# Gate projection per head with a broadcast load into the cumulative scan, 71 routed tiles, one nop per step of scatters

## The edit

Wg is loaded as 16 heads (twice, to fill 32 columns) in place of 16 copies per head; each batch's gates then stand on 32 partitions of one PSUM tile, 64 partitions in all, and tanh and the multiply-add work on 64 x 128. Each chunk of 64 gates gets a place ahead of it (TZ = 65): there the scans' second operand puts a 1 (first) or a 0 (diag), and gz holds 0. The gates go to DRAM in four stores, and a new load (gch) spreads them over each head's 16 partitions for the scan to gam. gates stands earlier on VectorE, totals later, and gated_q is done one iteration later, first on GpSimd. RT, the number of routed tiles, is 71 in place of 72. scatter has one nop for its four indirect DMAs in place of four.

```diff
+    TZ = TS + 1
+    GP = 32
-    RT = TOPK * TOK // P + E
+    RT = (TOPK * TOK + E * (P - 1)) // P
-        gam = [in_late(N) for n in range(2)]
+        gam = [in_late(NU * A * TZ).rearrange("p (u a t) -> p u a t", u=NU, t=TZ) for n in range(2)]
-        gbc = [in_late(2 * 4 * A * TS).rearrange("p (w n) -> p w n", w=2) for n in range(2)]
+        gbc = [in_late(2 * 4 * A * TZ).rearrange("p (w n) -> p w n", w=2) for n in range(2)]
-        eg = sa("eg", [P, A * NU, TS])
-        gz = sa("gz", [P, A * NU, TS])
-        g0 = sa("g0", [P, A * NU, TS])
+        eg = sa("eg", [B * GP, NU, TS])
+        gz = sa("gz", [B * GP, NU, TZ])
+        gch = [sa(f"gch{n}", [P, NU * A * TZ]) for n in range(2)]
-        gates_d = nc.dram_tensor("gate_scratch", [2, NU, GH, A * TS], F32).ap()
+        gates_d = nc.dram_tensor("gate_scratch", [2, GH, NU, A * TZ], F32).ap()
...
             def store_gates(s):
-                need(sp, S["gz_ready"], 2 * (s + 1))
+                need(sp, S["gz_ready"], s + 1)
+                need_dma(sp, gch_loaded, s - 2)
                 for w in range(2):
                     need_dma(sp, [g_loaded[n][w] for n in range(2)], s - 2, NU)
-                sp.dma_start(gates_d[s % 2].rearrange("u h n -> h u n"),
-                             gz[0:P:DH, :, :].rearrange("p (u a) t -> p u (a t)", u=NU)).then_inc(g_stored[s % 2], 16)
+                for b in range(B):
+                    for g in range(GR):
+                        own = b * GP + g * GH
+                        sp.dma_start(gates_d[s % 2].rearrange("h u (b g t) -> b g h u t", b=B, g=GR)[b, g],
+                                     gz[own:own + GH, :, :]).then_inc(g_stored[s % 2], 16)
...
             def spread_gates(s):
-                need_dma(sp, g_stored, s)
+                need_dma(sp, g_stored, s, A)
+                need(sp, S["gam_ready"], s - 1)
+                sp.dma_start(gch[s % 2][:, :], gates_d[s % 2].rearrange("h u n -> h (u n)").unsqueeze(1)
+                             .broadcast_to([GH, DH, NU * A * TZ])).then_inc(gch_loaded[s % 2], 16)
                 for w in range(2):
                     need(sp, S["decay_ready"], 2 * (s - 2) + w + 1)
                     for u in range(NU):
-                        sp.dma_start(gbc[s % 2][u * TS:(u + 1) * TS, w, :],
-                                     gates_d[s % 2, u, w * 4:(w + 1) * 4].rearrange("h n -> (h n)").unsqueeze(0)
-                                     .broadcast_to([TS, 4 * A * TS])).then_inc(g_loaded[s % 2][w], 16)
+                        sp.dma_start(gbc[s % 2][u * TS:(u + 1) * TS, w, :].rearrange("p (h n) -> p h n", h=4),
+                                     gates_d[s % 2, w * 4:(w + 1) * 4, u].unsqueeze(0)
+                                     .broadcast_to([TS, 4, A * TZ])).then_inc(g_loaded[s % 2][w], 16)
...
             def gate(s):
                 need(act, S["g_done"], s + 1)
-                need(act, S["gz_ready"], 2 * s)
-                for g in range(GR):
-                    act.activation(eg[:, :, :].rearrange("p (u b g) t -> p g b u t", u=NU, b=B)[:, g],
-                                   X2[:, g * B * P:(g + 1) * B * P].rearrange("p (b u t) -> p b u t", b=B, u=NU),
-                                   ACT.Tanh, bias=hbg[:, g:g + 1], scale=0.5).then_inc(S["eg_ready"], 1)
+                need(act, S["gz_ready"], s)
+                act.activation(free2(eg[:, :, :]), X2[0:B * GP, 0:P], ACT.Tanh, bias=hbg[:, :], scale=0.5)\
+                   .then_inc(S["eg_ready"], 1)
...
             def scatter(s):
                 need(pool, S["pos_ready"], s // BATCH + 1)
                 need(pool, S["xn2_ready"], B * (s + 1))
+                settle(pool)
                 for b in range(B):
                     for k in range(TOPK):
-                        settle(pool)
                         pool.indirect_dma_start(
...
             for i in range(FIRST, LAST):
+                on(gated_q, i - 2)
                 on(rstd_x, i)
                 on(rstd_x1, i - 3)
                 on(scatter, i - XB)
                 on(rstd_o, i - 2)
-                on(gated_q, i - 1)
                 on(residual, i - 2)
...
             def project_g(s):
                 need(pe, S["kT_ready"], s)
-                project(s, 4, X2, "g_done")
+                need(pe, S["xnT_ready"], s + 1)
+                for k in range(KC):
+                    for b in range(B):
+                        last = mm(X2[b * GP:(b + 1) * GP, 0:P], wg[:, k, :], xnT[s % 2][:, k, b * P:(b + 1) * P],
+                                  start=(k == 0), stop=(k == KC - 1))
+                last.then_inc(S["g_done"], 1)
...
             def gates(s):
-                need(dve, S["eg_ready"], GR * (s + 1))
-                need_dma(dve, g_stored, s - 1)
-                need(dve, S["gam_ready"], s)
-                V.tensor_scalar(gz[:, :, 1:TS], eg[:, :, 1:TS], 0.5, 0.5, ALU.mult, ALU.add).then_inc(S["gz_ready"], 1)
-                V.tensor_scalar(g0[:, :, 0:1], eg[:, :, 0:1], 0.5, 0.5, ALU.mult, ALU.add).then_inc(S["gz_ready"], 1)
+                need(dve, S["eg_ready"], s + 1)
+                need_dma(dve, g_stored, s - 1, A)
+                V.tensor_scalar(gz[:, :, 1:TZ], eg[:, :, :], 0.5, 0.5, ALU.mult, ALU.add).then_inc(S["gz_ready"], 1)
 
             def totals(s):
-                need(dve, S["gz_ready"], 2 * (s + 1))
+                need_dma(dve, gch_loaded, s)
                 need(dve, S["qg_ready"], NU * (s - 1))
                 need(dve, S["state_ready"], NU * (s - 1))
-                V.tensor_tensor_scan(gam[s % 2], free2(gz[:, :, :]), free2(g0[:, :, :]), 0.0, ALU.mult, ALU.add)\
+                V.tensor_tensor_scan(free3(gam[s % 2]), gch[s % 2][:, :], free2(first[:, :, :]), 0.0, ALU.mult, ALU.add)\
                  .then_inc(S["gam_ready"], 1)
...
                 on(top, i - 4)
+                on(gates, i - 1)
                 on(lambda s: weigh(s, 0), i - 2)
                 on(masked_update, i - 2)
-                on(gates, i - 1)
                 on(advance, i - 2)
...
                 on(lambda s: weigh(s, 1), i - 2)
                 on_batch(place_rows, i - 4)
-                on(totals, i - 1)
                 on(k_feature, i - 1)
...
+                on(totals, i - 1)
                 on(scan, i - 1)
```

More of the change, by code:

```diff
@@ L88, in sandwich_kernel @@
     T0 = EARLY + RT
-    assert (B, GR, KC, TOPK) == (2, 2, 2, 2) and C % 2 == 0 and HC * D == MW and RT % 2 == 0
+    assert (B, GR, KC, TOPK) == (2, 2, 2, 2) and 2 * HEADS == GP and C % 2 == 0 and HC * D == MW
     assert C * B <= 256
@@ L166, in sandwich_kernel @@
         um = in_late(NU * A * 32)
-        gbc = [in_late(2 * 4 * A * TS).rearrange("p (w n) -> p w n", w=2) for n in range(2)]
-        dec = in_late(2 * 4 * A * TS).rearrange("p (w n) -> p w n", w=2)
-        wT = sa("wT", [P, 5, KC, D])
+        gbc = [in_late(2 * 4 * A * TZ).rearrange("p (w n) -> p w n", w=2) for n in range(2)]
+        dec = in_late(2 * 4 * A * TZ).rearrange("p (w n) -> p w n", w=2)
+        wT = sa("wT", [P, 4, KC, D])
+        wg = sa("wg", [P, KC, GP])
         gw = sa("gw", [P, KC, E])
-        hbg = sa("hbg", [P, GR])
-        diag = sa("diag", [P, GH * GR, TS])
+        hbg = sa("hbg", [B * GP, 1])
+        diag = sa("diag", [P, 4 * A, TZ])
+        first = sa("first", [P, NU * A, TZ])
         later = sa("later", [P, P], BF16)
@@ L231, in sandwich_kernel @@
         CONSTANTS = 16
-        VINIT = 12
+        VINIT = 13
         w_loaded = [sem(f"w{n}_loaded") for n in range(5)]
@@ L240, in sandwich_kernel @@
         g_stored = [sem(f"g_stored{n}") for n in range(2)]
+        gch_loaded = [sem(f"gch_loaded{n}") for n in range(2)]
         g_loaded = [[sem(f"g_loaded{n}_{w}") for w in range(2)] for n in range(2)]
@@ L317, in load_weight @@
             if n == 4:
-                for g in range(GR):
-                    eng.dma_start(wraw[:, 4, g, :], Wg[g * GH:(g + 1) * GH, :].unsqueeze(1).broadcast_to([GH, DH, D]))\
-                       .then_inc(w_loaded[4], 16)
+                for n in range(GP // HEADS):
+                    eng.dma_start(wraw[n * HEADS:(n + 1) * HEADS, 4, 0, :], Wg[:, :]).then_inc(w_loaded[4], 16)
                 return
@@ L357, in sync_a @@
                 load_weight(sp, n)
-            for g in range(GR):
-                sp.dma_start(hbg[:, g:g + 1], bg[g * GH:(g + 1) * GH].unsqueeze(1).unsqueeze(2)
-                             .broadcast_to([GH, DH, 1])).then_inc(hbg_loaded, 16)
+            sp.dma_start(hbg[:, :], bg.unsqueeze(0).unsqueeze(2).broadcast_to([B * GP // HEADS, HEADS, 1]))\
+              .then_inc(hbg_loaded, 16)
             for i in range(FIRST, LAST):
@@ L389, in turn_weights @@
                     act.wait_ge(S["wT_done"], j + 1)
-                    act.activation(free2(wT[:, n]), bank[n][:, :], ACT.Copy, scale=SCALE if n == 0 else 1.0)\
-                       .then_inc(S["wT_ready"], 1)
+                    turned = free2(wg[:, :, :]) if n == 4 else free2(wT[:, n])
```

(40 more changed lines are left out.)

## What the kernel has to compute

```python
q, k, v = heads(ln(x) @ Wq.T), heads(ln(x) @ Wk.T), heads(ln(x) @ Wv.T)
q, k = elu(q * SCALE) + 1, elu(k) + 1
gate = sigmoid(ln(x) @ Wg.T + bg)            # one number per token and head
def step(S, inp):                            # over 2048 tokens
    q_t, k_t, v_t, g_t = inp
    S = g_t[:, :, None, None] * S + k_t[..., :, None] * v_t[..., None, :]
    return (S, einsum('bhi,bhij->bhj', q_t, S))
x = x + ln(y @ Wo.T)
z = ln(x)
top_v, top_i = top_k(z @ gate_w, 2)          # weights w: softmax over the two
ffn = sum_e w[e] * swiglu(z, ew1[e], ew2[e], ew3[e]) + swiglu(z, sw1, sw2, sw3)
out = x + ln(ffn)
```

## Baseline

| what | us |
|---|---|
| three runs | 861.78, 869.47, 4262.65 (median 869.47) |
| profiled execution, time and span | 862.22, 860.5 |
| TensorE busy | 773.5 (90%) |
| VectorE busy | 557.4 (65%) |
| ScalarE busy | 423.4 (49%) |
| GpSimd busy | 405.4 (47%) |
| decay scan (L855), 32 of 2,284 ns | 72.1 |
| scatter (L561), 64 of 1,391 ns | 89.0 |

### One profiled run, no edit

How to read it: one execution, slowest core, us unless ns; L and a number is a source line. 1 busy time by engine, 2 the same in 40 slices (tenths; PEclk the granted TensorE clock), 3 DMA queues, 4 the chain that set the end, 5 groups by cost and what they waited for, 6 DMA issues and landing times.

```text
span 860.5 us, 24375 instructions
## 1 busy us (share of the span) xinstructions
PE 773.5 (90%) x8205; PEld 546.6 (64%) x8205; DVE 557.4 (65%) x1195; ACT 423.4 (49%) x811; POOL 405.4 (47%) x436
## 2 busy tenths in 40 slices
PE   5699988898999983899999999999999999998782
PEld 4477767787787763466666666666666666664441
DVE  5899979897978992699433433433343334378785
ACT  4465656565766552343444444444444444445452
POOL 4133436776776676781899970000000000358883
PEclk9899989999999997899999999999999999999997
DMA  7423333444453447881111211111121111236564
GB/s 245 114 75 88 108 89 112 114 128 116 129 151 116 125 122 250 277 295 45 44 61 56 63 56 62 58 61 59 56 62 57 62 57 62 89 108 208 179 196 134
DMA packets 71382, 96.56 MB, mean 112 GB/s; under 512 B 8800, under 2 KB 58080, under 8 KB 71264
## 3 DMA queue, kind: packets, MB, share of 16 engines
q1 hardware_dynamic: 58560, 68.78, 27.2%
q0 software_dynamic: 6528, 17.83, 6.2%
q10 hardware_dynamic: 6176, 8.40, 3.1%
HBM read 63.25 MB, written 31.72 MB: 110 GB/s over the span
## 4 chain that ended last, share of the span: by engine, by line
PE 46%; POOL 7%; issue 4%; DVE 3%; DMA 2%; ACT 1%; POOLq 0%; ACTq 0%; DVEq 0%
PE bank L1230 26%; PE bank L1240 13%; POOL ya L1494 5%; PE bank L1221 4%; PE bank L1215 2%; DMA ya<-ys_scratch,pos_all 1%; POOL rsc L1500 1%; POOL xs_scratch L561 0%; ACT lnc L1312 0%; DVE cmb L1389 0%; DVE cmb L1395 0%; DVE gl L1429 0%; PE bank L754 0%; DMA ys_scratch<-yo 0%; DVE gg L1447 0%
## 5 line engine op out<-in xcount | busy, mean ns | idle before, releaser
L1230 PE MATMUL bank<-W,xh 128*128 (+1 forms) x832 | 249.4, 382 | 11.4 <-DVE xl L1436 11.0
L1494 POOL DMA_INDIRECT ya<-ys_scratch,pos_all x64 | 65.0, 1016 | 249.9 <-DMA ys_scratch<-yo 232.5
L1429 DVE TENSOR_TENSOR gl<-bank,gh 128x512 f16<-128x512 f32 x104 | 71.7, 690 | 162.8 <-ACT gh L1280 162.8
L1230 PE MATMUL bank<-W,xl 128*128 (+1 forms) x416 | 158.5, 381 | 0.0
L1240 PE MATMUL bank<-W,gh 128*128 (+1 forms) x832 | 141.9, 273 | 0.2 <-DVE gl L1429 0.2
L1230 PEld LDWEIGHTS bank<-W,xh 128*128 128x128 f16 x832 | 80.4, 98 | 69.8 <-DVE xl L1436 15.8
L1447 DVE SCALAR_TENSOR_TENSOR gg<-sl,w_scale,bank 128x512 f32<-128x512 f32 x104 | 77.6, 746 | 55.7 <-PE bank L1230 51.7
L1240 PE MATMUL bank<-W,gl 128*128 (+1 forms) x416 | 113.4, 273 | 0.0
L561 POOL DMA_INDIRECT xs_scratch<-xn,posi x64 | 89.0, 1391 | 31.4 <-issue 19.3
L1240 PEld LDWEIGHTS bank<-W,gh 128*128 128x128 f16 x832 | 81.3, 98 | 31.6 <-issue 0.4
L1304 ACT ACTIVATE yo<-bank,w_scale 128x256 f32<-128x256 f32 x72 | 34.2, 475 | 125.6 <-PE bank L1240 125.6
(11 more groups left out here) (176 smaller groups left out, 1273.9 us busy)
## 6 DMA issues: line engine op xcount, KB each, us to landing
W<-gate_scratch SPq DMA_DIRECT2D x64, 256.0 KB, 3.9
xt<-xs_scratch SPq DMA_DIRECT2D x104, 128.0 KB, 2.1
ys_scratch<-yo SPq DMA_DIRECT2D x72, 128.0 KB, 1.7
W<-in_L_ffn_ew_dram ACTq DMA_DIRECT2D x15, 512.0 KB, 5.8
W<-in_L_ffn_ew_dram SPq DMA_DIRECT2D x9, 512.0 KB, 8.1
x_in<-in_L_attn_x_dram SPq DMA_DIRECT2D x16, 256.0 KB, 3.5
x_scratch<-x SPq DMA_DIRECT2D x16, 256.0 KB, 2.2
xs_scratch<-xn SPq DMA_DIRECT2D x16, 256.0 KB, 3.0
```

Source lines behind the costliest of these rows:

```text
L1230: last = mm(dst[t.side][:, :], a[t.side][:, k, :], W16[:, e, m, s, k * H:(k + 1) * H], start=(n == 0), stop=(n == 3 * KC - 1))
L1429: V.tensor_tensor(gl[u.side][:, :, :].rearrange("p c t -> p (c t)"), pGT[:, :], gh[u.side][:, :, :].rearrange("p c t -> p (c t)"), ALU.sub ...
L1494: pool.indirect_dma_start(ya[c.side][b][k][:, :], None, ys_d[:, :], bass.IndirectOffsetOnAxis(ap=pos_all[:, c.index, n:n + 1], axis=0)).th ...
```

## Measured

New time over old: 1.0177, so slower.

The changed kernel took 880.59 us (median; 874.72 to 889.12), the kernel before 864.95 us beside it. The ratio is 1.0177, with a 95% interval of 1.0136 to 1.0218: slower by about 15 us. The profiled execution has a span of 874.6 us, against 860.5 us.

The account below looks back on a forecast made before the run. TensorE and VectorE were taken to share the limit in the attention steps, TensorE alone in the tile stage. 9 us from 15 steps plus 4.6 us for the tile, about 14 us off 862 to 869, gave 852 us (838 to 866).

Parts of the forecast that it names:

- strongest way to a slower kernel: Attention steps: decay loads land so late that every step waits 2 us more; 882 us in all; slower 0.05.
- the net of 0.6 us gained in a step: Attention steps: saved work and earlier gates outweigh the longer way through DRAM by 0.6 us a step, 9 us over 15.
- The gates are computed about 2 us earlier and that pays for most of the longer way.: Attention steps: gates computed ahead of weigh and the masked update, about 2 us earlier, cover most of the added DRAM transfers.
- TensorE has 1.0 us less to do in a step.: Gate projection of each attention step: eight passes of 128 columns in place of 256, from 1.99 us to about half.
- VectorE saves about 0.7 us in a step.: Attention steps: one gate operation (0.43 us) and most of another (0.51 us) go; scans grow under 0.1 us together.
- The tile is worth 4.6 us whole.: Tile stage: TensorE has no gap, so one routed tile less saves its whole 4.56 us, as the tail starts at its end.

## Review

### Why the prediction was wrong

It forecast 852 us, between 838 and 866 us and faster than before; the kernel took 880.59 us against 864.95 us, 1.8% slower (ratio 1.0177).

**The main cause** is the way of the forget gates through DRAM: four stores in place of one, a new 266 KB load ahead of the decay loads, and decay loads in pieces of 1,040 bytes. Put alone into the kernel before, these transfers (with pieces of 1,024 bytes) cost 4.58% (902.08 us against 859.7 us), about 39 us, and VectorE's wait for the decay loads went from 11.9 to 55.9 us in 260 us of steps. That is more than the whole loss of 15 us; taken as a difference, the rest of the change gave back some 24 us, of which the dropped tile is 4 us. How the other 20 us divide among earlier gates, less work and later totals was not measured. From the other side: when on the changed kernel only the new load was put behind the decay loads (and its scan an iteration later), the gates of the last step came 11.8 us earlier, 2.7 us behind those of the kernel before in place of 14.5 us.

The prediction had named this cause as the strongest way to a slower kernel, at 882 us, and given a slower kernel 0.05. The step that failed is the net of 0.6 us gained in a step, in which the earlier gates were to pay for most of the longer way. That 882 us lies so near the measured time is partly luck: it had every one of 15 steps wait 2 us more. VectorE's waits for gate loads rose by 15.5 us in 260 us (11.9 to 27.4 us), about 1.2 us a step; 12 steps lengthened by 0.83 us each, and nearly as much again was lost ahead of them and behind them.

1. *The gates are computed about 2 us earlier and that pays for most of the longer way.* It does not. They are early enough: their operation ends 2.7 us after the start of `keep` (VectorE's weighting of the keys by the decay) in one step of the changed kernel, 5.6 us after it in one of the kernel before. But the first decay load was issued 4.6 us after the gates in place of 1.9 to 2.2 us, and a decay load took 6.0 us to land in place of 3.9 us. Together about 4.6 us more, against 2.9 us earlier. The three more stores and the new load were seen but never priced. The trace before had their price: a store held the queue for 0.64 us, and each decay load for 0.59 us (median). Three stores and one load are an estimated 2.5 us by that; they took 2.6 us (0.66 x 3 + 0.59). TensorE, which needs `keep` behind the decay scan, waited 19.1 us for it in 260 us, against 1.6 us in the kernel before. The chain of the changed kernel shows the loop closed: gates, stores, landing, new load (gch), decay loads, decay scan, statistics, expert choice, next gates, in both steps between 218 and 258 us. The Trainium skill, page "DMA: Bandwidth & Descriptors", section "Anatomy of one DMA — SWDGE (gpsimd) path", holds that a DMA's fixed cost lies mostly in its completion, the write's receipt at the target. The stores here go another path, from the sync queue; their last one took 1.76 us from the end of the chain's third store issue to the next load's issue, its own issue of about 0.65 us included, so the landing of a store stood in front of the loads of every step. How much of that is the receipt, no row here shows.

2. *TensorE has 1.0 us less to do in a step.* It had 1.36 us less (1.99 to 0.63 us), and nothing of it reached the time: TensorE's busy share fell from 96 to 82 us in 100 us. Relief of an engine counts only in the steps where that engine ends last, and VectorE's waits for TensorE were 12.7 us in 260 us before, 5.1 us after.

3. *VectorE saves about 0.7 us in a step.* Its gate operations did fall, from 10.3 to 2.6 us in 12 steps. Part of the 10.3 us was stretching beside GpSimd: the operation of 8 elements, read at 434 ns as a mean of six, has a median of 168 ns and one of 1,243 ns. But its busy time in those 12 steps was 203.8 us before and 204.6 us after. The state's two operations took back 5.0 us, and the scans 1.3 us; some 2 us more are not accounted for, as neighbouring operations overlap in the rows. The forecast took the move of gated_q (the gated queries) as free, but GpSimd now multiplies the queries by gam right while VectorE advances the state. In the steps between those gates, 24 of the 48 state operations overlapped with that product and took 0.71 us each on average, 23 ran free of GpSimd's two large operations in 0.29 us each; before, 12 of 48 overlapped with the residual's addition on GpSimd (0.78 us each), and 36 took 0.29 us each. The groups of the state's operations of the kernel before (71.05 to 301.69 us) and after (75.65 to 316.22 us):

```profile
L896 DVE TENSOR_TENSOR sdec<-state,W 128x128 f32<-128x128 f32 x24 | 11.8, 490 | 0.4
L901 DVE TENSOR_TENSOR state<-sdec,W 128x128 f32<-128x128 f32 x24 | 8.0, 331 | 0.8
```

```profile
L914 DVE TENSOR_TENSOR sdec<-state,W 128x128 f32<-128x128 f32 x24 | 13.5, 562 | 0.4
L919 DVE TENSOR_TENSOR state<-sdec,W 128x128 f32<-128x128 f32 x24 | 11.3, 473 | 0.8
```

   and one of the places, from the timeline of the kernel after:

```profile
240.74 1.38 POOL L580 TENSOR_TENSOR W<-qT,W 128x256 f32<-128x256 f32 x2
240.76 0.82 DVE L914 TENSOR_TENSOR sdec<-state,W 128x128 f32<-128x128 f32 x1
241.61 0.66 DVE L919 TENSOR_TENSOR state<-sdec,W 128x128 f32<-128x128 f32 x1
```

   The same two operations take 0.29 us each at 242.30 and 242.63 us, when the query product has ended. The Trainium skill, page "SBUF — State Buffer", section "SBUF: two separate sides", says that VectorE with two operands in SBUF and a GpSimd operation that reads SBUF take one shared pair of ports in turns, for a whole instruction each. The trace agrees with that: VectorE's two operations, stretched to 0.82 and 0.66 us, end at 241.58 and 242.27 us, each within 0.2 us of the end of one of GpSimd's two (half of the 1.38 us each).

4. *The tile is worth 4.6 us whole.* This held nearly: first to last expert matmul 494 us in place of 498 us.

So where the forecast had 0.6 us less in a step, a step was 0.83 us longer over 12 steps, with 4.6 us more ahead of them and 4.8 us more between the last gates and the first tile.

**What stays open.** The costs do not add up. Three more stores alone cost 1.3% and the short pieces alone 0.4%, but all the transfers 4.6%; the extra load was never put in alone. Shortening the way on the changed kernel gave the whole kernel little: with two stores it took 877.79 us (ratio 1.0184, no better than the change's 1.0177), with the new load behind the decay loads 870.97 us (1.0105), with both 871.63 us (1.0131). In the last the wait for loads was 8.5 us in 260 us, less than the kernel before had, and still it wasn't faster, as VectorE then waited 27.2 us for TensorE. So the way of the gates sets the changed kernel's steps, but close behind it stands a second limit that shows as waits for TensorE, and its cause is open. With the new load behind, much of what the steps gained was lost again after the last decay scan (41.7 us to the first expert matmul, against 34.7 us in the changed kernel and 32.4 us before), where the gated queries, moved an iteration later, now stand in the chain; the moves of operations on VectorE and GpSimd were never made alone on the kernel before. Why the first three steps lost 4.6 us was not followed up. A lower clock as a cause by itself finds no support in the changed kernel: with matmuls without a use added the mean granted clock went from 0.95 to 0.98, and no time came back (ratio 1.0236, against 1.0177).

### What to carry to other kernels

Where a scan already waits for data that goes out to DRAM and comes back, count the transfers between the producer and it, and add each one's issue, in series, to the landing; saved work on the engines doesn't pay for them once that loop is the longest. Such a path has slack, though, and its cost has to be measured and not multiplied: three more stores cost 1.3% here, all the transfers 4.6%. When an operation is moved in one engine's order, look up what runs on the other engine at its new place: here a "free" move on GpSimd went with 5 us more on VectorE in 12 steps. In this case a wait of under 5% of the time in the profile before was near enough to the limit that lengthening it was the likely case, not the tail.

### What the runs showed of the hardware

- A DMA on the sync queue held it for 0.37 to 0.66 us in most cases, and not by its size: 0.66 us for a store of gates of 4.1 KB, 0.59 us for the load of 260 KB, 0.37 us for the store of the residual sums (x) with 256 KB. Single decay loads held it for up to 2.27 us.
- Decay loads in four pieces of 1,024 bytes a row landed in 5.1 us, in one piece of 4,096 bytes in 3.9 us, with the same bytes. But pieces of 4,096 bytes also took 5.0 us when only three more stores went ahead of them, so the size of the pieces is not the only thing that the landing depends on.
- TensorE's granted clock fell to its lower level (1.2 of 2.4 GHz) after stretches in which the engine had idled. In the changed kernel it had nothing to do from 204.04 to 208.25 us, and the eight matmuls of the value projection soon behind that took 3.54 us at a mean granted clock of 0.54, 1.99 us elsewhere. The Trainium skill, page "TensorE: Matmul & The Clock Gate", part 1, calls the clock throttled until activity releases it; that agrees with the rise from 0.95 to 0.98 when matmuls without a use were added.
- In the same gap the profile shows no releaser, the DMA engines were busy, and one fetch of instructions ran (the DMA view of the changed kernel, 203 to 209 us; packets, MB, share of 16 engines):

```profile
q1 hardware_dynamic: 1114, 1.08, 78.5%
q0 software_dynamic: 180, 0.50, 25.1%
q8 instruction: 1, 0.02, 1.4%
```

  That TensorE waited for its code behind the loads would fit; no run tested it. Such gaps without a releaser on the attention matmuls were 11.0 us in 260 us in the kernel before, 9.8 us in the changed one, and 22.0 us with two stores and the new load behind the decay loads, so they may be part of what keeps that last kernel from gaining.
